# A fused warp, FFN, pooling and adapter kernel: x3 as one matrix product, x2 W1 ahead of the mixing, b2 as a broadcast tile, and a new order of the start

### What does this kernel compute?

```python
x = x + rigid_transform(x, fside, angle)               # bilinear gather, per image
x = x + ffn_with_lora(x, expert)                       # 512 -> 2048 -> 512, relu, rank 16 corrections
# pooling, for each image
a = tanh(x @ W1 + b1) @ v                              # one score for each row
p = softmax(where(mask[prompt], a, -1e30))             # 128 x 128
x = x + (p @ x) / count
# adapter of the image's language
h = relu(x @ lW1[lang] + lb1[lang])
y = x + h @ lW2[lang] + lb2[lang]
x = x + layernorm(y) * gamma[lang] + beta[lang]
```

### What was edited?

The pooling's softmax is scaled by 1/(sum x count) and the identity is added to it, on VectorE, giving M = I + diag(s) P; its transpose on TensorE then makes x3 = M x2 in one product, which ScalarE copies out. The adapter's first product takes the transposed x2 that is there already, x2 W1, and a second product with M's transpose gives (M x2) W1; the second set of transposes goes. b2 is loaded as a broadcast tile and added to x3 on VectorE; the one-hot products, the three bfloat16 parts and their set-up go. In the set-up, VectorE's evacuations, register loads and the products of the second pair are put elsewhere. The core of the diff:

```diff
+                sp.dma_start(b2_b[:, k, :], lb2[pick, :].broadcast_to([T, D])).then_inc(lang_in[k], 16)
...
-                def add_pooled(k):
...
-                    v.scalar_tensor_tensor(x3, pooled_in[k][:, :], ps, x3, ALU.mult, ALU.add).then_inc(x3_ready, 1)
+                def mix_probs():
+                    n = c * 2
+                    dve.wait_ge(probs_ready, n + 2)
+                    link(v.reciprocal(pool_scale[:, :], row_sum[:, :]))
+                    link(v.tensor_tensor(pool_scale[:, :], pool_scale[:, :], inv_count[:, bass.ds(n, 2)], ALU.mult))
+                    for k in range(2):
+                        v.scalar_tensor_tensor(probs[:, k, :], probs[:, k, :], pool_scale[:, k:k + 1], ident[:, :],
+                                               ALU.mult, ALU.add).then_inc(mix_ready, 1)
+                def add_bias(k):
...
+                    v.tensor_tensor(y[:, k, :], x2[:, 1 - q, k, :], b2_b[:, k, :], ALU.add).then_inc(bias_added, 1)
                 def adapted(k):
...
-                    v.tensor_tensor(yk, wide_ps[:, :], x2[:, 1 - q, k, :], ALU.add).then_inc(adapt_read, 1)
+                    v.tensor_tensor(yk, x3_ps[k][:, :], yk, ALU.add).then_inc(adapt_read, 1)
...
                 if only_buffer:
                     for part in range(HALF // CHUNK):
+                        evacuate_low(1)
                         offsets(0, part)
                     products(0, 0, HALF)
-                    hidden_low(0)
...
-                    for part in range(HALF // CHUNK):
-                        offsets(0, part, w + 1, q)
-                    products(0, 0, HALF, w + 1)
                     return
...
                 if isinstance(i, int) and i == 0:
                     dve.wait_ge(inputs_out, 16 * (1 + 2 * E))
                     dve.wait_ge(experts_out, 16 * (1 + OB_COPIES))
+                    products(0, 0, 20)
+                    hidden_low(0)
+                    products(0, 20, HALF)
...
                 hidden_low(3)
                 if warp:
                     weigh_rows(1)
+                if tail:
+                    mix_probs()
...
+                def copy_x3(k):
+                    act.wait_ge(pooled_ps, c * 2 + (k + 1))
+                    s.activation(x2[:, 1 - q, k, :], x3_ps[k][:, :], ACT.Copy).then_inc(x3_ready, 1)
+                def copy_x2_lw1(k):
+                    act.wait_ge(g_ps, c * 2 + (k + 1))
+                    s.activation(x2_lw1[:, k, :], mid_ps[:, 0:T], ACT.Copy).then_inc(g_ready, 1)
...
                 def probs_T(k):
-                    pe.wait_ge(probs_ready, n + 1)
+                    pe.wait_ge(mix_ready, n + 1)
...
-                def x3_T(k):
+                def adapter_first(k):
...
+                        last = t.matmul(mid_ps[:, 0:T], xT[:, k, m, :], lw1[:, k, m, :], start=(m == 0), stop=(m == KT - 1))
                 def adapter_in(k):
...
-                        last = t.matmul(mid_ps[:, 0:T], lw1[:, k, m, :], xT[:, k, m, :], start=(m == 0), stop=(m == KT - 1))
+                    t.matmul(mid_ps[:, 0:T], x2_lw1[:, k, :], probsT[:, k, :], start=True, stop=True).then_inc(h_ps, 1)
                 def adapter_out(k):
...
-                    t.matmul(wide_ps[:, :], hA[:, k, :], lw2[:, k, :], start=True, stop=False)
-                    pe.wait_ge(lang_ready, c + 1)
-                    t.matmul(wide_ps[:, :], lang_now[:, k, :], lb2_parts[:, :], start=False, stop=True).then_inc(adapt_ps, 1)
+                    t.matmul(x3_ps[k][:, :], hA[:, k, :], lw2[:, k, :], start=True, stop=True).then_inc(adapt_ps, 1)
```

More of the change, by code:

```diff
@@ L105, in build @@
         N_PROD = TAPS * TAPS * D // 2
+        unread = experts[:, cuts_now[-1] + 2 * N_PROD:cuts_now[-1] + 2 * N_PROD + 2 * D].bitcast(fp32)
         prod_b = experts[:, cuts_now[-1]:cuts_now[-1] + 2 * N_PROD].bitcast(fp32)
@@ L110, in build @@
         vneg = sb("vneg", [A, T])
-        lb2_parts = sb("lb2_parts", [96, D], bf16)
         ident = sb("ident", [128, 128])
         prompt_mask = sb("prompt_mask", [T, 3, T])
+        x2_lw1 = prompt_mask[:, 0:2, :]
         is_prefix = sb("is_prefix", [128, B])
@@ L161, in build @@
         lb1_now = sb("lb1_now", [A, 2])
-        lang_now = sb("lang_now", [96, 2, T], bf16)
         var_eps = sb("var_eps", [T, 2])
@@ L171, in build @@
         beta_b = sb("beta_b", [T, 2, D])
+        b2_b = beta_b
         NA = B + 1
@@ L193, in build @@
         wide_ps = banks[7]
-        pooled_in = [tr_ps, wide_ps]
+        x3_ps = [tr_ps, wide_ps]
         in_loaded = sem("in_loaded")
@@ L214, in build @@
         ev_dve = sem("ev_dve")
-        lb2_zero = sem("lb2_zero")
-        lb2_in = sem("lb2_in")
         pix_out = sem("pix_out")
@@ L259, in build @@
         x3_ready = sem("x3_ready")
-        x3T_ps = sem("x3T_ps")
+        mix_ready = sem("mix_ready")
+        g_ps = sem("g_ps")
+        bias_added = sem("bias_added")
+        g_ready = sem("g_ready")
         h_ps = sem("h_ps")
@@ L273, in build @@
         act_chain = sem("act_chain")
-        lang_ready = sem("lang_ready")
         experts_out = sem("experts_out")
@@ L310, in build @@
         st_cwoa = [gamma_b[:, 0, :], gamma_b[:, 1, :], beta_b[:, 0, :], beta_b[:, 1, :]]
-        lb2_stage = lw2[0:96, 0, :]
         def load_wi(eng, r):
@@ L504, in _ @@
             sp.dma_start(st_lb1, lb1).then_inc(small_in, 16)
-            sp.wait_ge(lb2_zero, 1)
-            for n in range(3):
-                sp.dma_start(lb2_stage[n * 32:n * 32 + NL, :], lb2).then_inc(lb2_in, 16)
             sp.wait_ge(consts_ready, 12)
@@ L572, in _ @@
             g.memset(prompt_mask[:, :, :], 0.0).then_inc(pool_chain, 1)
-            g.memset(lb2_stage, 0.0).then_inc(lb2_zero, 1)
             g.memset(one[:, :], 1.0).then_inc(consts_ready, 1)
@@ L817, in _ @@
             dve.wait_ge(small_in, 16 * SMALL)
[L818 to L828, removed]
+            v.tensor_scalar(vneg[:, :], ident[:, :], 0.0, avc[:, 0:1], ALU.mult, ALU.subtract).then_inc(set_ready, 1)
             evacuate_low(4)
@@ L1012, in mask_scores @@
                                            op0=ALU.add, op1=ALU.min, accum_out=neg_max[:, k:k + 1]).then_inc(masked_ready, 1)
-                def add_pooled(k):
-                    n = c * 2 + k
[L1017 to L1022, removed]
-                    v.scalar_tensor_tensor(x3, pooled_in[k][:, :], ps, x3, ALU.mult, ALU.add).then_inc(x3_ready, 1)
+                def mix_probs():
[7 more added lines that the diff above has]
+                def add_bias(k):
+                    n = c * 2 + k
+                    dve.wait_ge(x3_ready, n + 1)
+                    dve.wait_ge(lang_in[k], c * 64 + 64)
+                    ge(dve, stored[k], c * 16)
+                    v.tensor_tensor(y[:, k, :], x2[:, 1 - q, k, :], b2_b[:, k, :], ALU.add).then_inc(bias_added, 1)
                 def adapted(k):
@@ L1029, in adapted @@
                     dve.wait_ge(adapt_ps, n + 1)
-                    ge(dve, stored[k], c * 16)
-                    v.tensor_tensor(yk, wide_ps[:, :], x2[:, 1 - q, k, :], ALU.add).then_inc(adapt_read, 1)
+                    dve.wait_ge(bias_added, n + 1)
+                    v.tensor_tensor(yk, x3_ps[k][:, :], yk, ALU.add).then_inc(adapt_read, 1)
                 def centre(b, k):
@@ L1036, in centre @@
                     dve.wait_ge(squares, b * 2 + (k + 1))
-                    dve.wait_ge(lang_in[k], b * 48 + 48)
+                    dve.wait_ge(lang_in[k], b * 64 + 64)
                     link(v.scalar_tensor_tensor(yk, yk, neg_mean[:, k:k + 1], gamma_b[:, k, :], ALU.add, ALU.mult))
@@ L1056, in body @@
                     for part in range(HALF // CHUNK):
+                        evacuate_low(1)
                         offsets(0, part)
                     products(0, 0, HALF)
-                    hidden_low(0)
                     for half in range(4):
+                        behind = (lambda part: offsets(half + 1, part)) if half < 3 else (lambda part: offsets(0, part, w + 1, q))
                         if half:
@@ L1065, in body @@
                         add_column(half, 1)
-                        if half < 3:
-                            offsets(half + 1, 0)
+                        behind(0)
                         add_column(half, 2)
-                        if half < 3:
-                            offsets(half + 1, 1)
+                        behind(1)
                         weigh_rows(half)
-                        if half < 3:
-                            offsets(half + 1, 2)
+                        behind(2)
                         next_fractions(half)
                         add_row(half, 1)
-                        if half < 3:
-                            offsets(half + 1, 3)
+                        behind(3)
                         add_row(half, 2)
@@ L1114, in body @@
                     products(1, 4, 8)
-                hidden_low(0)
+                if not (isinstance(i, int) and i == 0):
+                    hidden_low(0)
                 if warp:
```

(76 more changed lines are left out.)

### Where does the old version spend its time?

One profiled execution on the slowest core, in us unless ns is written; L12 is line 12 of the kernel. 1 busy time (PEld: TensorE's weight loads), 2 busy tenths in 40 slices (PEclk: granted clock), 3 DMA queues, 4 the chain that ended last, 5 costly groups with the idle time before them and its releaser, 6 DMA issues.

```text
span 2041.0 us, 51990 instructions
## 1 busy us (share of the span) xinstructions
PE 1941.8 (95%) x15166; PEld 1303.3 (64%) x15166; DVE 1833.9 (90%) x6410; ACT 1012.4 (50%) x2676; POOL 1022.7 (50%) x1066
## 2 busy tenths in 40 slices
PE   4559999999999999999999999999999999999996
PEld 2336667666666676666666666666676666666763
DVE  8889999999999999999999999999999999999932
ACT  2434545555555455555545555555455555554533
POOL 5314474666454564544774645654544664765101
PEclk9779999999999999999999999999999999999998
DMA  9965565665567556655665665556656655663222
GB/s 219 253 190 141 129 144 142 155 159 148 137 155 165 147 142 160 153 144 136 162 149 154 141 168 140 139 145 171 147 145 151 159 149 135 152 163 120 77 81 72
DMA packets 340309, 302.98 MB, mean 148 GB/s; under 512 B 186562, under 2 KB 264460, under 8 KB 339642
## 3 DMA queue, kind: packets, MB, share of 16 engines
q1 hardware_dynamic: 294234, 184.03, 35.6%
q0 software_dynamic: 42624, 109.35, 21.9%
q10 hardware_dynamic: 3168, 6.29, 1.0%
HBM read 273.71 MB, written 65.70 MB: 166 GB/s over the span
## 4 chain that ended last, share of the span: by engine, by line
PE 65%; DVE 12%; DMA 6%; issue 6%; POOL 6%; ACT 3%; DVEq 2%; SPq 0%; POOLq 0%; ACTq 0%
PE bank L1573 25%; PE bank L1535 22%; POOL work L611 5%; DMA work<-strips,gather_now 4%; PE bank L1391 3%; DVE work L900 2%; PE bank L1467 2%; PE bank L1566 2%; DVE experts L900 2%; PE bank L1510 2%; PE bank L1520 2%; PE bank L1493 2%; PE bank L1542 2%; DVEq L879 1%; PE bank L1586 1%
## 5 line engine op out<-in xcount | busy, mean ns | idle before, releaser
L611 POOL DMA_INDIRECT work<-strips,gather_now x512 | 784.0, 1531 | 155.0 <-issue 135.2
L1535 PE MATMUL bank<-x1T,wiT 128*128 128x256 f16 x6144 | 757.3, 273 | 6.2 <-ACT hidden_parts L1360 6.2
L1573 PE MATMUL bank<-woT,hidden_parts 128*128 128x512 f16 x3072 | 738.7, 380 | 0.0
L1535 PEld LDWEIGHTS bank<-x1T,wiT 128*128 128x128 f16 x6144 | 598.1, 98 | 143.2 <-issue 45.8
L1573 PEld LDWEIGHTS bank<-woT,hidden_parts 128*128 128x128 f16 x3072 | 279.7, 98 | 287.9
L1358 ACT ACTIVATE hidden<-bank 128x256 f32<-128x256 f32 x512 | 196.4, 384 | 477.9 <-PE bank L1542 444.3
L900 DVE TENSOR_TENSOR work<-work 128x72 f32<-128x72 f32 x2112 | 387.3, 284 | 43.3 <-DMA work<-strips,gather_now 31.9
L900 DVE TENSOR_TENSOR experts<-work 128x72 f32<-128x72 f32 x1984 | 359.4, 283 | 0.5
L607 POOL TENSOR_TENSOR gather_now<-group_now,no_offset 128x8 int32<-128x8 int32 x64 | 28.5, 445 | 429.9 <-DVE experts L900 372.8
L995 DVE TENSOR_TENSOR hidden_parts<-hidden,hidden_parts 128x512 f16<-128x512 f32 x256 | 175.1, 684 | 22.0 <-ACT hidden_parts L1360 21.9
L1360 ACT ACTIVATE hidden_parts<-bank 128x256 f16<-128x256 f32 x512 | 193.9, 379 | 0.0
(11 more groups left out here) (207 smaller groups left out, 2449.5 us busy)
## 6 DMA issues: line engine op xcount, KB each, us to landing
strips<-in_x_dram SPq DMA_DIRECT2D x64, 532.0 KB
lw<-in_L_cond_W_dram SPq DMA_DIRECT2D x128, 256.0 KB, 4.8
xs<-in_x_dram SPq DMA_DIRECT2D x64, 256.0 KB, 3.0
experts<-ib_dram SPq DMA_DIRECT2D x64, 256.0 KB
gamma_b<-in_L_cond_gamma_dram SPq DMA_DIRECT2D x64, 256.0 KB, 5.5
x<-in_L_cond_beta_dram POOLq DMA_DIRECT2D x64, 256.0 KB, 5.4
out_dram<-y SPq DMA_DIRECT2D x64, 256.0 KB, 2.1
work<-strips,gather_now POOLq DMA_INDIRECT x512
```

Of the source, the lines that this page charges most:

```text
L611: g.indirect_dma_start(out=win[:, k, gi, :], out_offset=None, in_=first_half if isinstance(a, int) and a == 0 else flat, in_offset=bass.In ...
L1535: t.matmul(b[:, 0:2 * T], wiT[:, ws, m, tile(f)], x1T[:, xs_, m, :], start=(m == 0 and ws + xs_ == 0), stop=False)
L1573: last = t.matmul(down_ps[k][:, :], hidden_parts[:, hs, f % RING, k * T:(k + 1) * T], woT[:, ws, f, :], start=(first and n == 0), stop=False)
```

### How long did it take before?

| | before |
|---|---|
| median of 3 runs | 2043.69 us (2041.38 to 2043.97) |
| the profiled execution | 2042.64 us, span 2041.0 us |
| TensorE busy | 1941.8 us (95%) |
| VectorE busy | 1833.9 us (90%) |
| ScalarE busy | 1012.4 us (50%) |
| GpSimd busy | 1022.7 us (50%) |
| two pairs, 1067.0 to 1184.5 us | TensorE 116.94, VectorE 109.81, ScalarE 61.32, GpSimd 65.00 us busy; DMA share 0.62 |
| HBM read, written | 273.71 MB, 65.70 MB |

### What happened to the run time?

The edit cost 0.57% of the run time.

The changed kernel takes 2054.89 us (median of 5 runs, 2051.9 to 2058.2) against 2043.97 us (5 runs, 2041.38 to 2045.51) of the kernel before on the same chip: a ratio of 1.0057 with a 95% interval of 1.0043 to 1.0072, slower by 0.57%. The profiled execution is the slowest of the five, 2058.2 us with a span of 2056.5 us, 15.5 us over the span before; sizes read from it are on the high side of what the median moved (10.9 us).

What follows compares the result with a forecast made beforehand. TensorE was taken to set the pace of the steady pairs, busy 116.94 of 117.5 us, with VectorE close behind. 2043.7 - 17 (pairs) - 5 (start) - 2 (end) gave about 2019 us, range 1999 to 2041.

Steps and rivals of the forecast that it cites:

- The step that failed: Steady pairs: ScalarE stays off the path, VectorE gains about 0.4 us of work; about 21 pairs at 0.8 us save 17 us.
- What leaves TensorE: Steady pairs: four-transpose sets (0.88 us) and bias products (0.44) go, two products (0.44) come; net 0.88 us a pair.
- The 11 pairs said to be set by the gather: Steady pairs where VectorE waits about 2.9 us for gathered windows; a shorter TensorE was to gain nothing there.
- The start: Set-up and first pair: TensorE's 4.50 us wait for the low-rank copy and the bias split go; counted as 5 us.
- The end: Last pair: its chain loses a transpose, a copy and an addition; counted as 2 us.
- The rival named in the prediction: b2's 512 KB a pair makes every pair wait for the gather, 59.3 us, about 2060 us total; chance of slower 0.13.

### Why was the prediction wrong?

The prediction was 2019 us, with a range of 1999 to 2041; the kernel took 2054.89 us, against 2043.97 before.

**The main cause.** The steady pairs got no shorter, 58.57 us for a usual one against 58.52 before, because the change closed a ring of waits between three engines. VectorE now makes the mixing matrix M, TensorE waits for it (0.50 us in a usual pair), ScalarE waits for TensorE's x2 W1 (2.23 us) and then runs the warp's hat function and a hidden tile, and VectorE waits for that tile (2.10 us) before it can go on to the next M. With M made 2.3 us earlier in VectorE's program, and nothing else changed, the usual pair took 57.82 us and the kernel 2035.66 us, 0.49% faster than the kernel before. Taking only ScalarE's part out of the ring, by running the hat ahead of the copies, brought 58.22 us and 2050.6 us, since VectorE then waited 1.30 us for x3's copy, which hangs on M as well. VectorE's added work by itself is not the cause: it was the same with M early.

**The step that failed** is that ScalarE "stays off the path" and VectorE's addition was only counted in work, as about 0.4 us a pair, so that 21 pairs were to give 17 us. The 30 pairs behind the first took 2.6 us more instead. ScalarE is 49% busy and VectorE 90%, and neither became much busier; what counted was that each engine's order is fixed, and that a copy waiting at the head of ScalarE's queue holds up the FFN's tile behind it. The Trainium skill, "Perfetto Trace Analysis", section "Optimization Strategy", advises to find the gaps of the engine that is contended, to see which semaphore it waits on and which instruction raises it, and to make that dependency start sooner. The trace agrees: TensorE's gap of 0.50 us a pair led to VectorE's mixing, and starting that sooner took the ratio to the kernel before from 1.0057 to 0.9951, about 22 us.

**What leaves TensorE** was sized at net 0.88 us a pair and counted as 0.8. That was nearly right, once the ring was open: 58.52 - 57.82 = 0.70 us in the usual pair, and 58.67 - 57.87 = 0.80 in the mean of 30. The new products cost 0.22 us each, as forecast.

**The 11 pairs said to be set by the gather**, those in which VectorE waits for the gathered windows, were counted as giving nothing. That was wrong, in the other direction. In the kernel before they did take longer than the others, 58.7 to 59.4 us against 58.52. But with M early the mean over 30 pairs, 57.87 us, is hardly above the usual 57.82: the gather's waits had already gone in the changed kernel (31.9 us to 4.0), so those pairs gained at least as much as the others. Why they went was not isolated; GpSimd, which issues the gather, is busy 56.44 us in the same two pairs, 65.00 before.

**The start** was to give 5 us. TensorE's 4.50 us wait for the low-rank copy did go, and its product came 4.2 us earlier within the first pair; but that pair took 62.96 us in place of 58.52, and the second pair began 7.5 us later in the profiled execution (197.12 against 189.64 us). Of this 3.0 us are a later start of the first pair, which in kernels with the same set-up varied from 130.87 to 134.16 us. With M early, putting the old order of the start back as well brought the ratio to the kernel before from 0.9951 to 0.9911 (2027.09 us), about 8 us; on the changed kernel itself it went only from 1.0057 to 1.0043 (2053.17 us), which the intervals don't tell from nothing. Why the new order costs time is not shown. A likely part is that the moved products stand behind a wait for the publishing of the experts' weights (7.76 us in the profiled execution with M early): with M early and that wait put behind the products the kernel took 2031.38 us, a ratio of 0.9932 against 0.9951, but these intervals overlap, and the profile of the changed kernel lists no such wait. What else the first pair loses is only read from traces: the products that now fall inside it, and a wait of 3.96 us for the gather.

**The end** was to give 2 us and lost 5.4. With b2's tile loaded for the first pair alone, the time from the last pair's start to the end was 91.1 us, against 96.7 with all loads and 91.3 before; so even without the load the shorter chain gave only 0.2 of the 2 us. In the last pair the tile is loaded with nothing beside it to hide the load, ahead of gamma's; TensorE waits 3.34 us, and then works at a granted clock of 0.53 to 0.50.

**The rival named in the prediction**, that b2's 512 KB a pair would make every pair wait for the gather and take 59.3 us, gave a total (2060 us) nearer to the result, but its reason was wrong. The gather's waits fell from 31.9 to 4.0 us, and with the loads left out the usual pair stayed at 58.58 us; with all of them and M early it was 57.82 us.

**The sum of the profiled execution** is 7.5 us at the start, 2.6 in 30 pairs and 5.4 at the end: the 15.5 us between the spans. Against the gains of 5, 17 and 2 us that were counted, the start missed by 12.5 us, the pairs by 19.6 and the end by 7.4, so the ring is about half of the distance. With M early the same three terms are 201.35 - 189.64 = 11.7, 30 x (57.87 - 58.67) = -24.0 and 96.6 - 91.3 = 5.3 us, together the 7.0 us by which that span is shorter than the one before.

### What carries over to other kernels?

When work moves from one engine to another, follow the handovers round, not only the busy time: if engine A waits for B once in a pair and B, over a third engine, for A once in the same pair, the ring of the two waits can set the period, as it did here with no engine busy all the time. The sign here was a small wait in every period on both sides (0.50 and 2.10 us in a usual pair), and the remedy was to move the producer earlier, which cut every way round, rather than to clear one consumer's queue. Price the first and the last pair by themselves: a load that cost the usual pair nothing cost 5.6 us at the end, where nothing ran beside it.

### What did the runs show of the hardware that was not expected?

TensorE's clock came into the end. In these rows of the kernel after, the window and its length are followed by the busy us of TensorE, its weight loads, VectorE, ScalarE and GpSimd; the granted clock stands third from the end, before the DMA share and GB/s.

```profile
2032.00:2034.00 2.00, 0.00 (x0) 0.00 (x0) 0.00 (x0) 0.00 (x0) 0.00 (x0) 1.00 0.91 306
2034.00:2036.00 2.00, 1.63 (x7) 1.63 (x8) 0.69 (x1) 0.00 (x0) 0.00 (x0) 0.53 0.51 183
2036.00:2038.00 2.00, 1.35 (x7) 1.06 (x6) 0.69 (x1) 0.77 (x2) 0.00 (x0) 0.50 0.03 10
```

With b2's tile loaded for the first pair alone:

```profile
2040.00:2044.00 4.00, 2.55 (x18) 2.17 (x18) 1.39 (x2) 1.04 (x3) 0.00 (x0) 1.00 0.28 104
```

In both kernels the clock had risen from 0.50 to 1.00 shortly before these products, and in the kernel after it was still 1.00 while TensorE waited for the DMA. After 3.34 us without a product, TensorE went on at 0.53 and then 0.50 of its clock, which is the 1.2 GHz of its two levels, and the same eight products took 2.08 us; with a wait of 0.52 us they ran at 1.00 (2.4 GHz) in 1.16 us. The Trainium skill, "TensorE: Matmul & The Clock Gate", section "HAM oscillation — how this bites in real kernels", describes a kernel whose waits for a DMA throttle the clock, so that the next burst of products starts at half rate; this trace agrees, with 0.53 behind the wait. The DMA wait at the end is thus paid twice here, once as the wait and once in the products that follow.

The wait for the publishing of the experts' weights differed much between executions with the same set-up: 7.76 us with M early and 10.06 us with b2 loaded for the first pair alone, while in the profiled execution of the changed kernel the products of VectorE that stand behind it began at 136.60 us with no such wait listed. Why isn't known.
